# Four gathered-row buffers, four staged indices, low-part products last and four tiles a turn in a mixture-of-experts loop

## The diff under test

Each gathered tile has one of four row buffers and four staged input indices instead of two; the output indices keep two. The clipped values move from `work` to `scratch`, and the gather of tile 3 waits for the shared expert's last product. VectorE stages the index three tiles ahead instead of two, and does clip and gate before `x_low` and `take_p`. TensorE does the products with a high-part operand first and those with a low part last, with the wait for the low part just before the latter. In ScalarE, TensorE, VectorE and GpSimd a turn of the loop holds four tiles instead of two, with a remainder of two when the number of pairs is odd. The experts' numbers are read a step earlier and carried in registers. The tile table is two columns wider.

```diff
-TABW = MAXT + 4
+TABW = MAXT + 6
+XRING = 4
...
-        xg = work[:, 0:2 * WX].rearrange("p (b n) -> p b n", b=2)
-        xgT_hi = over("xgT_hi", "work", 2 * WX, [P, 2, D])
-        guc = work[:, 2 * WX + 2 * D:2 * WX + 2 * D + 4 * I].rearrange("p (b n) -> p b n", b=2)
+        xg = work[:, 0:XRING * WX].rearrange("p (b n) -> p b n", b=XRING)
+        xgT_hi = over("xgT_hi", "work", XRING * WX, [P, 2, D])
+        guc = scratch[:, 2 * D:4 * D].rearrange("p (b n) -> p b n", b=2)
...
# GpSimd
-            def fetch(u, par):
+            def fetch(u, i, slot):
+                if i is not None:
+                    pool.wait_ge(gathered[slot % 2], i * 16)
                 wait_alone(staged_in, u + 1)
-                pool.indirect_dma_start(out=xg[:, par, :], out_offset=None, in_=h2_dram,
-                                        in_offset=bass.IndirectOffsetOnAxis(ap=stage[:, par, 0:1], axis=0))\
-                    .then_inc(gathered[par], 16)
+                pool.indirect_dma_start(out=xg[:, slot, :], out_offset=None, in_=h2_dram,
+                                        in_offset=bass.IndirectOffsetOnAxis(ap=stage_in[:, slot:slot + 1], axis=0))\
+                    .then_inc(gathered[slot % 2], 16)
...
             for u in range(2, 5):
-                fetch(u, u % 2)
+                if u == XRING - 1:
+                    pool.wait_ge(sy_done, NT)
+                fetch(u, u // 2, u % XRING)
...
-            with pool.Fori(3, pairs) as i:
-                for par in range(2):
-                    fetch(i * 2 + par, par)
-                    send(i * 2 - 4 + par, par)
+            def fetch_and_send(q, tiles):
+                for n in range(tiles):
+                    fetch(q * 4 + (2 + n), q * 2 + (1 + n // 2), (2 + n) % XRING)
+                    send(q * 4 + n - 2, n % 2)
+            with pool.Fori(1, quads) as q:
+                fetch_and_send(q, 4)
+            with pool.If((pairs & 1) != 0):
+                fetch_and_send(quads, 2)
...
# ScalarE: step(t, i, par, start, before, e)
-                e = split_at(t)
...
-                return e
+                return split_at(t + 1)
...
# TensorE
+                        if lo_w:
+                            mm = pe.matmul(ps[:, 2 + par, :], xgT_lo[:, par, cols], w_hi[:, :, kc, :], start=False, stop=(kc == C - 1))
+                        else:
+                            pe.matmul(ps[:, 2 + par, :], xgT_hi[:, par, cols], w_hi[:, :, kc, :], start=(kc == 0), stop=False)
+                            mm = pe.matmul(ps[:, 2 + par, :], xgT_hi[:, par, cols], w_lo[:, :, kc, :], start=False, stop=False)
...
-                pe.wait_ge(xgT_ready, t + 1)
+                pe.wait_ge(x_hi, t + 1)
...
-                first_product(range(C // 2))
+                first_product(False, range(C - 1))
                 after = expert_of(t + 1)
                 if start >= 1:
                     act_transposes(t - 1, 1 - par, start)
-                transpose_x(t + 1, i + par, 1 - par, first=(start == 0))
-                first_product(range(C // 2, C)).then_inc(gu_done, 1)
+                transpose_x(t + 1, i + par, 1 - par, (n + 1) % XRING, first=(start == 0))
+                first_product(False, (C - 1,))
+                pe.wait_ge(xgT_ready, t + 1)
+                first_product(True, range(C)).then_inc(gu_done, 1)
...
# TensorE, second
-                pe.wait_ge(actT_ready, t + 1)
+                pe.wait_ge(act_hi, t + 1)
...
                 for m in range(IC):
-                    cols = slice(m * P, (m + 1) * P)
-                    mm = split_product(...)
+                    hi = actT_hi[:, par, m * P:(m + 1) * P]
+                    pe.matmul(y, hi, d_hi[:, m, :], start=(m == 0), stop=False)
+                    pe.matmul(y, hi, d_lo[:, m, :], start=False, stop=False)
+                pe.wait_ge(actT_ready, t + 1)
+                for m in range(IC):
+                    mm = pe.matmul(y, actT_lo[:, par, m * P:(m + 1) * P], d_hi[:, m, :], start=False, stop=(m == IC - 1))
...
# VectorE, step (act_low(t - 1) stays first, split_lo stays last)
-                take_p(t + 1, 1 - par)
-                x_low(t + 1, 1 - par)
-                e = split_at(t)
-                clip(t, par, first=(start < 2))
-                gated(t, par)
+                clip(t, par, first=(start < 2))
+                e, following = split_at(t), expert_of(t + 1)
+                gated(t, par)
+                x_low(t + 1, 1 - par)
+                take_p(t + 1, (n + 1) % XRING, following)
```

More of the change, by code:

```diff
@@ L110, in layer @@
         pcol = sb("pcol", [P, 4])
-        stage = sb("stage", [P, 2, 2], I32)
+        stage_in = sb("stage_in", [P, XRING], I32)
+        stage_out = sb("stage_out", [P, 2], I32)
         etab = sb("etab", [1, 2, TABW], I32)
-        tend_i = sb("tend_i", [1, NE + 1], I32)
+        tend_i = sb("tend_i", [1, NE + 2], I32)
         ps = ctx.enter_context(nc.psum_tensor("ps", [P, 8, 512], F32))
@@ L486, in _ @@
                     for u in range(2):
-                        fetch(u, u)
+                        fetch(u, None, u)
             pool.wait_ge(tables_ready, 1)
             pairs = pool.value_load(tend_i[0:1, NE:NE + 1], min_val=TOK * K // P // 2 - 2, max_val=MAXT // 2 - 2) + 2
+            quads = pool.value_load(tend_i[0:1, NE + 1:NE + 2], min_val=TOK * K // P // 4 - 1, max_val=MAXT // 4 - 1) + 1
             def send(u, par):
                 wait_alone(y_ready, u + 1)
-                pool.indirect_dma_start(out=acc_dram[par], out_offset=bass.IndirectOffsetOnAxis(ap=stage[:, par, 1:2], axis=0),
+                pool.indirect_dma_start(out=acc_dram[par], out_offset=bass.IndirectOffsetOnAxis(ap=stage_out[:, par:par + 1], axis=0),
                                         in_=ye[:, par, :], in_offset=None, compute_op=ALU.add)\
@@ L503, in _ @@
             send(0, 0)
-            fetch(5, 1)
+            fetch(5, 2, 1)
             pool.wait_ge(zeros_stored, 16)
             send(1, 1)
-            with pool.Fori(3, pairs) as i:
-                for par in range(2):
-                    fetch(i * 2 + par, par)
-                    send(i * 2 - 4 + par, par)
-            fetch(pairs * 2, 0)
-            for n in range(4):
-                send(pairs * 2 - 4 + n, n % 2)
+            def fetch_and_send(q, tiles):
[6 more added lines that the diff above has]
+                fetch_and_send(quads, 2)
+            for n in range(2):
+                send(pairs * 2 - 2 + n, n)
             for par in range(2):
@@ L516, in _ @@
             pool.sem_inc(all_stored, 1)
+            for par in range(2):
+                pool.wait_ge(gathered[par], pairs * 16 + 16)
         @block.scalar
@@ L691, in _ @@
             pairs = sc.value_load(tend_i[0:1, NE:NE + 1], min_val=TOK * K // P // 2 - 2, max_val=MAXT // 2 - 2) + 2
+            quads = sc.value_load(tend_i[0:1, NE + 1:NE + 2], min_val=TOK * K // P // 4 - 1, max_val=MAXT // 4 - 1) + 1
             def act_high(t, par, first=False):
@@ L703, in evac_y @@
                     sc.wait_ge(stored[par], i * 16)
-                sc.activation(stage[:, par, 1:2], tab[:, bass.ds(t, 1), 1], ACT.Copy)
+                sc.activation(stage_out[:, par:par + 1], tab[:, bass.ds(t, 1), 1], ACT.Copy)
                 sc.activation(ye[:, par, :], ps[:, 6 + par, :], ACT.Identity, scale=pcol[:, bass.ds(at, 1)]).then_inc(y_ready, 1)
@@ L712, in split_at, with step @@
                 return sc.value_load(etab[0:1, 1, bass.ds(t, 1)], min_val=0, max_val=NE - 1)
-            def step(t, i, par, start, before):
+            def step(t, i, par, start, before, e):
                 if start >= 1:
@@ L727, in step, with steps @@
                     evac_y(t - 1, i - 1 + par, (t - 1) & 3, 1 - par, first=(start < 3))
-                return e
-            begun = None
+                return split_at(t + 1)
+            begun, e = None, split_at(0)
             for t in range(4):
[L732 to L736, removed]
+                begun, e = e, step(t, t // 2, t % 2, t, begun, e)
+            with sc.register("begun_split") as begun_reg, sc.register("split_now") as now_reg:
+                sc.reg_mov(begun_reg, begun)
+                sc.reg_mov(now_reg, e)
+                def steps(q, tiles):
+                    begun, e = (sc.snap(reg, min_val=0, max_val=NE - 1) for reg in (begun_reg, now_reg))
+                    for n in range(tiles):
+                        begun, e = e, step(q * 4 + n, q * 2 + n // 2, n % 2, 4, begun, e)
+                    sc.reg_mov(begun_reg, begun)
+                    sc.reg_mov(now_reg, e)
+                with sc.Fori(1, quads) as q:
+                    steps(q, 4)
+                with sc.If((pairs & 1) != 0):
+                    steps(quads, 2)
             act_high(pairs * 2 - 1, 1)
@@ L924, in slot_table, with transpose_x @@
                     mm.then_inc(batch_used, 1)
-            def transpose_x(t, i, par, first=False):
+            def transpose_x(t, i, par, slot, first=False):
```

(71 more changed lines are left out.)

4 lines of the change are left out of this document (1 added, 3 removed).

## The computation

```python
x = L0_attn_x                                   # (2, 1024, 512) float32: 2048 tokens
# modulation, layer norm, linear attention, x = x + ga * attention(h)
h = _layernorm(x) * (1 + cb) + sb
x = x + gb * ffn(h)

# ffn: T = 2048 tokens, D = 512, I = 256, E = 32 experts, K = 4 a token, ALPHA = 7
scores = jnp.sqrt(jax.nn.softplus(flat @ router_w.T))
_, idx = jax.lax.top_k(scores + expert_bias, K)
topv = jnp.take_along_axis(scores, idx, axis=1)
topv = topv / (topv.sum(axis=-1, keepdims=True) + 1e-20)
def expert(x, wg, wu, wd):
    g = jnp.clip(x @ wg.T, -ALPHA, ALPHA)
    u = jnp.clip(x @ wu.T, -ALPHA, ALPHA)
    return jax.nn.silu(g) * u @ wd.T
out = sum over e of probs[:, e] * expert(flat, wg[e], wu[e], wd[e]), plus the shared expert
```

## Baseline

| What | Before |
|---|---|
| Median of three runs (lowest, highest) | 893.72 us (893.64, 894.33) |
| Profiled execution: its own time | 895.59 us |
| Profiled execution: span | 893.8 us |
| Mean granted TensorE clock | 0.953 |
| TensorE busy | 771.1 us, 86% |
| VectorE busy | 575.4 us, 64% |
| ScalarE busy | 383.1 us, 43% |
| GpSimd busy | 298.2 us, 33% |
| DMA traffic | 138.88 MB, mean 155 GB/s |
| Gather of rows (L475) | 81 issues, mean 1003 ns |
| Scatter-add of results (L495) | 80 issues, mean 1938 ns |

### One profiled run, no edit

One profiled execution on the slowest core, in us unless ns is written; L12 is line 12 of the kernel. 1 busy time (PEld: TensorE's weight loads), 2 busy tenths in 40 slices (PEclk: granted clock), 3 DMA queues, 4 the chain that ended last, 5 costly groups with the idle time before them and its releaser, 6 DMA issues.

```text
span 893.8 us, 15585 instructions
## 1 busy us (share of the span) xinstructions
PE 771.1 (86%) x3592; PEld 574.3 (64%) x3594; DVE 575.4 (64%) x1154; ACT 383.1 (43%) x641; POOL 298.2 (33%) x234
## 2 busy tenths in 40 slices
PE   3799999989886589988899998999999999999900
PEld 1687888868763234374677776777777777777700
DVE  3755463257776834675767776767786777767448
ACT  3432332121243341102456665666675666655300
POOL 1000000003745300001256554556555555556400
PEclk9899999999998699989999999999999999999965
DMA  9706300050112401100288899788897988876588
GB/s 342 273 1 256 98 0 1 1 212 1 48 48 85 162 24 50 45 36 25 85 190 235 228 243 303 181 217 227 227 252 173 259 237 241 226 193 115 89 260 325
DMA packets 55115, 138.88 MB, mean 155 GB/s; under 512 B 7536, under 2 KB 7664, under 8 KB 54576
## 3 DMA queue, kind: packets, MB, share of 16 engines
q1 hardware_dynamic: 37088, 94.99, 30.0%
q0 software_dynamic: 18000, 43.54, 24.6%
HBM read 99.72 MB, written 38.80 MB: 155 GB/s over the span
## 4 chain that ended last, share of the span: by engine, by line
PE 63%; DVE 13%; DMA 10%; issue 5%; ACT 3%; POOL 3%; DVEq 2%; ACTq 0%; SPq 0%; POOLq 0%
PE ps L753 14%; PE ps L755 14%; PE ps L754 14%; PE ps L768 7%; DMA work<-h_rows,stage 6%; PE ps L931 3%; PE ps L896 3%; PE ps L997 2%; PE ps L780 2%; PE ps L748 2%; DMA expert_sums<-scratch,stage 2%; DMA w_big<-in_wmod_dram 1%; DVE w_qh L1494 1%; DVE work L1359 1%; DVE xs L1495 1%
## 5 line engine op out<-in xcount | busy, mean ns | idle before, releaser
L495 POOL DMA_INDIRECT expert_sums<-scratch,stage x80 | 155.1, 1938 | 137.7 <-ACT scratch L705 127.7
L753 PE MATMUL ps<-hi_ring,xgT_hi 128*128 x320 | 133.9, 419 | 6.0 <-DVE w_big L1410 4.1
L475 POOL DMA_INDIRECT work<-h_rows,stage x81 | 81.3, 1003 | 142.4 <-DVE stage L1373 73.0
L755 PE MATMUL ps<-hi_ring,xgT_lo 128*128 x320 | 126.6, 396 | 0.0
L754 PE MATMUL ps<-w_big,xgT_hi 128*128 x320 | 125.9, 394 | 0.0
L1410 DVE TENSOR_TENSOR w_big<-w_big,hi_ring (+1 forms) x64 | 112.2, 1758 | 4.8 <-issue 4.8
L665 ACT ACTIVATE hi_ring<-w_big (+1 forms) x64 | 94.7, 1488 | 25.2 <-issue 25.2
L435 POOL TENSOR_TENSOR xs<-xs,scratch 128x512 f32<-128x512 f32 x12 | 15.7, 1312 | 198.4 <-DVEq L1262 198.4
L753 PEld LDWEIGHTS ps<-hi_ring,xgT_hi 128*128 128x128 f32 x320 | 60.7, 190 | 19.1 <-issue 8.9
L755 PEld LDWEIGHTS ps<-hi_ring,xgT_lo 128*128 128x128 f32 x320 | 60.5, 189 | 13.6
L753 PE MATMUL ps<-hi_ring,actT_hi 128*128 x160 | 64.8, 405 | 3.2 <-DVE actT_lo L1456 2.8
(11 more groups left out here) (221 smaller groups left out, 1491.3 us busy)
## 6 DMA issues: line engine op xcount, KB each, us to landing
w_big<-in_gate_dram SPq DMA_DIRECT2D x32, 512.0 KB, 5.1
w_big<-in_up_dram SPq DMA_DIRECT2D x32, 512.0 KB, 6.7
w_big<-in_down_dram SPq DMA_DIRECT2D x32, 512.0 KB, 6.0
expert_sums<-scratch SPq DMA_DIRECT2D x1, 4352.0 KB, 17.2
xs<-in_x_dram SPq DMA_DIRECT2D x4, 1024.0 KB, 10.4
h_rows<-work SPq DMA_DIRECT2D x4, 1024.0 KB, 4.2
expert_sums<-scratch SPq DMA_DIRECT2D x16, 256.0 KB, 2.0
w_qh<-expert_sums SPq DMA_DIRECT2D x8, 512.0 KB, 9.8
```

What stands on the lines that cost most here:

```text
L475: pool.indirect_dma_start(out=xg[:, par, :], out_offset=None, in_=h2_dram, in_offset=bass.IndirectOffsetOnAxis(ap=stage[:, par, 0:1], axis ...
L495: pool.indirect_dma_start(out=acc_dram[par], out_offset=bass.IndirectOffsetOnAxis(ap=stage[:, par, 1:2], axis=0), in_=ye[:, par, :], in_of ...
L753: pe.matmul(out, hi, w_hi, start=first, stop=False)
L755: return pe.matmul(out, lo, w_hi, start=False, stop=last)
```

## Expected

TensorE was taken to bound the expert loop, with about 30 us of stalls. Gains of 7, 8 and 6 us make 21, less 4 given back: net 17, so 893.7 - 17 = 877 us, between 868 and 888 with 8 chances in 10.

## Timing with the edit

The edit saved 1.3% of the run time.

| What | Before | After |
|---|---|---|
| Median of the timed runs (lowest, highest) | 893.80 us (893.64, 894.33) | 882.79 us (880.95, 884.75) |
| Ratio after to before, 95% interval | | 0.9866 (0.9833 to 0.9899) |
| Span of the profiled execution | 893.8 us | 879.2 us |
| First to last transposes of gathered rows (80 sets) | 409.3 us | 397.5 us |
| Scatter-add issue on GpSimd, mean | 1938 ns | 2239 ns |

The change is faster by 1.3% by this ratio, and by 11 us of the medians. The profiled execution is the fastest of the four and shows 14.6 us less: 11.8 us lie in the expert loop and 2.3 us ahead of it, where both kernels do the same work and where the two traces stand 1.1 us apart after 50 us already. So not all of the 14.6 us is the change's.

The account below looks back on a forecast made before the run.

Parts of the forecast that it names:

- About 30 us of stalls in the expert loop: TensorE's 77 turns in the expert loop take 5.16 us each against 4.77 without a visible stall: about 30 us.
- The second product no longer waits for the low part at its start, 7 us: TensorE: the second product's first four matmuls no longer wait for actT_lo, counted as a gain of 7 us.
- Clip ahead of x_low, 8 us: VectorE: clip ahead of x_low lets the activations come about 0.6 us sooner, a gain of 8 us.
- the 22.5 us of idle time ahead of the activations' transposes: TensorE's weight loads before L997 idle 14.1 + 8.4 us, because clip and gate come behind x_low on VectorE.
- Four tiles a turn, nothing: Four tiles a turn and the registers counted as nothing, since the loop's own instructions lie under running matmuls.
- The gather staged a turn earlier, 6 us: The gather, staged about a turn earlier, should lose nearly all its wait (costing 6.6 us), a gain of 6 us.
- 4 us given back: Loss of 4 us: two-split steps hold VectorE, later sends may hold ScalarE at result buffers, weights are needed sooner.
- The prediction's strongest way to the other side: GpSimd fetches when a send is due, ScalarE waits for its buffer: 23 us lost, about 898 us; chance of slower 0.07.
- The wait for split weights: TensorE, before L753: one wait of 4.1 to 4.5 us for split expert weights; 4.1 us of it stays.

## Looking back

### Why the prediction was right on the time and wrong on where it comes from

The prediction said 877 us, 868 to 888, and the median is 882.79. Direction and range hold, the range in part by luck: a term that was counted as nothing made up for three that were too large. In what follows a gap is the time from the start of one part of TensorE's turn to the start of the next, beyond what the shortest tenth of the turns needs, summed over 78 turns of a profiled execution. "Low parts last" is TensorE's new order of products, "clip first" is VectorE doing clip and gate ahead of x_low. Of the prediction's steps:

**About 30 us of stalls in the expert loop: right.** The gaps sum to 31.6 us before and 21.6 after, and the turn without a stall kept its 4.8 us.

**The second product no longer waits for the low part at its start, 7 us: right in kind, about 4 us by itself.** In the kernel before, with TensorE's low-part products last and nothing else, the time is 0.9948 of before (0.9929 to 0.9968), and the gaps ahead of the second product fall from 6.0 to 1.9 us. In the full change this order cannot be missed: with the second product's old order put back the kernel took 900.51 us.

**Clip ahead of x_low, 8 us: wrong in the full change.** It costs there. With VectorE's old order put back the kernel took 876.90 us (0.9817 of before, against 0.9866 for the change), and every run was faster than the fastest of the change. In the kernel before, with its two tiles a turn, it does gain: low parts last and clip first together gave 885.30 us (0.9893, 0.9861 to 0.9924), low parts last alone 890.97 us (0.9948, 0.9929 to 0.9968). That is about 5 us, and the gaps ahead of the activations' transposes were 8.2 against 11.5 us. So the step was right in kind for two tiles a turn, and failed beside the longer turns. The prediction read the 22.5 us of idle time ahead of the activations' transposes as waiting for the gate. Of 29 turns of the kernel before with a gap over 0.1 us there, 19 began the transposes at least 0.5 us after the gate had ended. What stands in between is TensorE's own register load of the next tile's expert number: in 26 of the 29 turns the transposes' first matmul came about 0.45 us after the end of this load, and in none of the 29 sooner. One such turn of the kernel before, the gate on VectorE, then the transposes' first weight load, then the load in TensorE's queue:

```profile
734.73 0.42 DVE L1452 TENSOR_TENSOR work<-work 128x256 f32<-128x256 f32 x1 [0.48 <-ACT work L709]
```

```profile
736.16 0.20 PEld L997 LDWEIGHTS ps<-ident,work 128*128 128x128 f32 x2 [0.54 <-issue]
```

```profile
L935 PEldq TENSOR_LOAD <-etab x1: 832/832/832, 734.9 to 734.9; - x1
```

The gate ended at 735.15, the load at 735.73, and the transposes came at 736.16. This wait, put down to "issue", was the load and what follows it in the queue.

**Four tiles a turn, nothing: the step that failed most, and the largest term.** With low parts last, four tiles a turn and two buffers, in VectorE's old order, the kernel took 881.09 us (0.9836), 1.1% less than with low parts last alone; the gaps ahead of the activations' transposes fell from 11.5 to 3.5 us. Once low parts come last, TensorE's load is slow and late mostly in the first tile of a loop turn. In the kernel before with low parts last, without and with clip first, it took a median of 0.3 us in the second tile of a turn, ending at the first product's start, and 0.8 to 0.9 us in the first tile, ending 0.9 to 1.0 us after it. Of the gaps ahead of the activations' transposes 6.7 us stand in first tiles and 4.5 in second ones without clip first, 7.0 and 0.9 with it. In the kernel before itself the load is slow in both tiles (medians of 0.70 and 0.66 us), and the gaps are 6.3 and 3.4 us. Four tiles a turn halve the number of first tiles. All of the load's times in a kernel (min, median, max ns), before and then after:

```profile
L935 PEldq TENSOR_LOAD <-etab x78: 297/674/964, 441.6 to 840.3; - x78
```

```profile
L960 PEldq TENSOR_LOAD <-etab x77: 297/308/1032, 442.4 to 825.1; - x77
```

What is measured is the gain of longer turns together with the experts' numbers carried in registers on ScalarE and VectorE, which that run also had; neither was tried apart. That they do it through TensorE's register load is read from the traces; no run took the load away.

**The gather staged a turn earlier, 6 us: wrong, about 1 us.** GpSimd's list is in order and has each gather behind the send of the tile five back. The index was ready sooner and the gather was not. In the kernel before, 41 of 75 gathers of the loop already went out within 0.4 us of the end of a send's issue, and the others 0.8 us after their index was there; after the change all 76 go out right behind a send. From issue to use it was 7.2 us (median) before and 6.9 after, and the gaps ahead of the rows' transposes went from 8.4 to 7.1 us. Here the index is staged at 643.54 to 643.68, and the gather that needs it goes out at 647.13, 0.31 us after the send. (The label on that send names the staging, but it needs none: its result was written at 643.43, and sends in both kernels start 0.8 us after their result, median.) VectorE's staging and weight split in the kernel after, then GpSimd:

```profile
643.54 0.14 DVE L1445 COPY stage_in<-top 128x1 int32 x1
643.60 1.75 DVE L1456 TENSOR_TENSOR w_big<-w_big,hi_ring  x1
```

```profile
642.44 0.99 POOL L479 DMA_INDIRECT work<-h_rows,stage_in  x1 [0.30 <-issue]
644.24 2.58 POOL L500 DMA_INDIRECT expert_sums<-scratch,stage_out  x1 [0.81 <-DVE stage_in L1445]
647.13 0.99 POOL L479 DMA_INDIRECT work<-h_rows,stage_in  x1 [0.31 <-issue]
...
709.44 1.59 POOL L500 DMA_INDIRECT expert_sums<-scratch,stage_out  x1 [3.05 <-ACT scratch L720]
```

With the gather moved ahead of that send, the time from issue to use rose to 9.1 us and these gaps fell to 1.3 us, but the kernel took 885.38 us: the sends came later, and ScalarE waited 62.5 us for its result buffer against 19.5.

**4 us given back: right that something is, and one of its reasons is in the traces.** The issue of a send lasts longer, and ScalarE's wait for its result buffer rose from 4.8 us before to 19.5 after; it is 3.0 with VectorE's old order. In the kernel before, 440 to 850 us:

```profile
ACT stage L704 <- DMA expert_sums<-scratch,stage: 4.8, 8, 1.3
```

The prediction's strongest way to the other side was that a gather goes out just when a send is due. That is not how it came: of 76 sends of the loop in the kernel after, 8 went out right behind a gather's issue. Their own issue grew from 1.94 to 2.24 us, mean. The wait for split weights stayed, at 4.2 us.

The main cause of the outcome, then: the change is 1.3% faster because TensorE's low-part products come last (0.5% alone) and because of four tiles a turn with carried numbers (1.1% more, measured with two buffers and VectorE's old order). Clip first takes 0.5% of this back. The four buffers brought nothing that could be told from noise (0.9836 without, 0.9817 with them, in VectorE's old order). These effects do not add: with clip first, buffers and longer turns together bring 0.3% (0.9893 to 0.9866, overlapping intervals); with the old order, 1.3% (0.9948 to 0.9817). So clip first and longer turns seem to be largely two ways to the same gain, and together they were worse than longer turns alone. Why clip first costs there is settled in part. With its register loads moved ahead of the clip the kernel took 880.99 us (0.9848) and the gaps sum to 20.2 us, against 21.6 in the change and 14.8 with the old order, so the loads are not most of it. Nor is the later staging of the index: every gather goes out at least 1.6 us after its index is there. What is left is that act_low and the sends come later (act_low ends 1.95 us after the start of the activations' transposes on average, against 1.64 with the old order), and TensorE's instruction stream with them: in the first tile of a loop turn its register load starts 0.39 us after the first product (median), against 0.26 us ahead of it with the old order. No run isolated that.

### What to carry to other kernels

Idle time put down to "issue" ahead of a group of matmuls deserves a look into TensorE's queue: a register load that the code needs for addresses may end there. A longer loop body can then be worth more than an earlier operand (here 1.1% against 0.5%), and the two together less than the longer body alone. Before adding buffers for a transfer, see what stands ahead of its issue on the engine that issues it; here an in-order list with an older send in front made them useless, and moving the transfer ahead only moved the wait to the send. Before pulling the critical operation ahead of another, ask what waits next for the one that is pushed back, and measure the order again when something else changes: clip ahead of x_low gained 0.5% with two tiles a turn (the index still staged ahead of the clip) and cost 0.5% with four (the index staged behind).

### What the runs showed of the hardware

**GpSimd's indirect DMA issues last longer while VectorE runs the weight split** (two inputs and the output in SBUF, 1.75 us). Of the 80 sends of the kernel after, 27 had no split running and took 1.59 us (median); 46 had over 0.8 us of overlap and took 2.67 us. In the lines above, the send at 644.24 lies under the split of 643.60 to 645.35 and takes 2.58 us, and the one at 709.44 lies under none and takes 1.59. With the gather ahead of the send, 77 of 80 sends met no split and took 1.59 us, and it was the gathers that rose, from a median of 0.99 to 1.74 us:

```profile
L500 POOL DMA_INDIRECT expert_sums<-scratch,stage_out x80: 1552/1590/1967, 444.7 to 842.5; - x80
```

```profile
L479 POOL DMA_INDIRECT work<-h_rows,stage_in x79: 985/1735/1741, 438.5 to 834.1; - x79
```

The split itself stays at 1.75 us. The Trainium skill, SBUF — State Buffer, section "Who interferes with whom", states that a VectorE instruction with two SBUF inputs contends with a GpSimd instruction that reads SBUF. These traces agree with that rule in so far as the indirect DMAs take their row numbers from SBUF (`stage_in`, `stage_out` in the kernel) and last longer only beside the split; no run shows which of their accesses is held.

**A register load from SBUF is not of one length.** On TensorE it took 297 to 964 ns in the kernel before and up to 1032 ns in the kernel after, with medians of 674 and 308 ns; on VectorE, one of 775 ns stood next to one of 312 ns in the same step.
